# Local attention: PSUM evictions moved from ScalarE to VectorE, a second bank for transposes and normalisation, an entry wait moved, prep spread differently

### Which function is being tuned?

```python
def _layer(x, wqkv, qs, ksc, wo, ...):          # called twice; b=8, n=2048, 8 heads of 64
    h = shift_token(x)                          # second half of features shifted by one token
    q, k, v = split(h @ wqkv)                   # to heads
    q = l2norm(q) * qs
    k = l2norm(k) * ksc
    q, k = rotary_xpos(q, k)
    o = local_attention(q, k, v)                # windows of 512: own and previous window, masked softmax
    x = x + merge_heads(o) @ wo
    ...                                         # feed-forward block, untouched by the change
```

### What does the change do?

Four things in `phase_inner_attn`. The wait for the rotary tables moves from the entry of VectorE to the first instruction that reads them. The evictions of the q, k, v projections, and the squares for the norms, are VectorE instructions in place of ScalarE ones; the square is now the product of the PSUM value and its bf16 copy. The transposes of v alternate between banks 5 and 4, and the normalising matmuls between banks 2 and 3. The prep is dealt out 4 pieces per slot (16) with 5 left behind the last slot, in place of 6, 6, 6 and 3.

```diff
         v_ones = ph.op("vector", lambda e: e.memset(vTMl[:, :, :, 64:65], 1.0), inc="V")
-        ph.entry["vector"] = [("Lo", l_rc)]
...
-            s_ev = ph.op("scalar", lambda e, dst=dst: e.activation(
-                dst, pb[:, 4, :], AF.Copy), waits=[("T", tlast)], inc="S")
-            s_sq = ph.op("scalar", lambda e, c4=c4: e.activation(
-                b.sq[:, c4, :], pb[:, 4, :], AF.Square), inc="S")
-            st["b4"] = ("S", s_sq)
-            kw = [("S", s_sq)]
+            s_ev = ph.op("vector", lambda e, dst=dst: e.tensor_copy(
+                dst, pb[:, 4, :]), waits=[("T", tlast)], inc="V")
+            s_sq = ph.op("vector", lambda e, c4=c4, dst=dst: e.scalar_tensor_tensor(
+                b.sq[:, c4, :], pb[:, 4, :], 1.0, dst, ALU.mult, ALU.mult), inc="V")
+            st["b4"] = ("V", s_sq)
+            kw = [("V", s_sq)]
...
-            uw = [("V", v_a)]
+            uw = [("V", v_a), ("Lo", l_rc)]
...
-            s_ev = ph.op("scalar", lambda e: e.activation(
-                v_sb[:], pb[:, 4, :], AF.Copy), waits=[("T", tlast)], inc="S")
-            st["b4"] = ("S", s_ev)
+            s_ev = ph.op("vector", lambda e: e.tensor_copy(
+                v_sb[:], pb[:, 4, :]), waits=[("T", tlast)], inc="V")
+            st["b4"] = ("V", s_ev)
             for tt in range(4):
-                twaits = [("S", s_ev)] + b5_wait()
+                bk = 5 - (tt % 2)
+                twaits = [("V", s_ev)] + (b5_wait() if bk == 5 else b4_wait())
...
-                    pb[:, 5, 0:64].bitcast(BF16),
+                    pb[:, bk, 0:64].bitcast(BF16),
...
-                st["b5"] = ("V", vt)
+                if bk == 5:
+                    st["b5"] = ("V", vt)
+                else:
+                    st["b4"] = ("V", vt)
...
-            n_slots = 4
-            per_slot = (len(prep_left) + n_slots - 1) // n_slots if prep_left else 0
+            per_slot = 4 if prep_left else 0
...
-            v_nrm = None
+            v_nrm_b = {2: None, 3: None}
             for c in range(4):
+                bankn = 2 + (c % 2)
                 wts = [("V", v_rcl)]
-                if v_nrm is not None:
-                    wts.append(("V", v_nrm))
-                if c == 0:
+                if v_nrm_b[bankn] is not None:
+                    wts.append(("V", v_nrm_b[bankn]))
+                if c < 2:
...
-                    pb[:, 2, :], b.c_sel[0:8, c * 128:c * 128 + 128], lsumb,
+                    pb[:, bankn, :], b.c_sel[0:8, c * 128:c * 128 + 128], lsumb,
...
-                    qv2[:, qpar, c, :], qv2[:, qpar, c, :], pb[:, 2, :], ALU.mult),
+                    qv2[:, qpar, c, :], qv2[:, qpar, c, :], pb[:, bankn, :], ALU.mult),
...
+            v_nrm = max(v_nrm_b[2], v_nrm_b[3])
```

More of the change, by code:

```diff
@@ L988, in emit_v_chunk @@
             st["t_cast"] = tlast
-            s_ev = ph.op("scalar", lambda e: e.activation(
-                v_sb[:], pb[:, 4, :], AF.Copy), waits=[("T", tlast)], inc="S")
-            st["b4"] = ("S", s_ev)
+            s_ev = ph.op("vector", lambda e: e.tensor_copy(
+                v_sb[:], pb[:, 4, :]), waits=[("T", tlast)], inc="V")
+            st["b4"] = ("V", s_ev)
             for tt in range(4):
-                twaits = [("S", s_ev)] + b5_wait()
+                bk = 5 - (tt % 2)
+                twaits = [("V", s_ev)] + (b5_wait() if bk == 5 else b4_wait())
                 if qb == 0 and c4 == 0 and tt == 0:
                     twaits.append(("V", v_ones))
-                t_tr = ph.op("tensor", lambda e, tt=tt: e.transpose(
-                    pb[:, 5, 0:64].bitcast(BF16),
+                t_tr = ph.op("tensor", lambda e, tt=tt, bk=bk: e.transpose(
+                    pb[:, bk, 0:64].bitcast(BF16),
                     v_sb[:, tt * 128:tt * 128 + 128], b.c_id[:]),
                     waits=twaits, inc="T")
-                vt = ph.op("vector", lambda e, qb=qb, tt=tt, c4=c4: e.tensor_copy(
+                vt = ph.op("vector", lambda e, qb=qb, tt=tt, c4=c4, bk=bk: e.tensor_copy(
                     vTMl[:, qb * 4 + tt, 2 * c4:2 * c4 + 2, 0:64],
-                    pb[:, 5, 0:64].bitcast(BF16)),
+                    pb[:, bk, 0:64].bitcast(BF16)),
                     waits=[("T", t_tr)], inc="V")
                 st["v_tr"] = vt
-                st["b5"] = ("V", vt)
+                if bk == 5:
+                    st["b5"] = ("V", vt)
+                else:
+                    st["b4"] = ("V", vt)
         def prep_thunks(qb):
@@ L1146, in phase_inner_attn @@
                         wts.append(("S", le))
-                t_rn = ph.op("tensor", lambda e, c=c: e.matmul(
-                    pb[:, 2, :], b.c_sel[0:8, c * 128:c * 128 + 128], lsumb,
+                t_rn = ph.op("tensor", lambda e, c=c, bankn=bankn: e.matmul(
+                    pb[:, bankn, :], b.c_sel[0:8, c * 128:c * 128 + 128], lsumb,
                     start=True, stop=True), waits=wts, inc="T")
-                v_nrm = ph.op("vector", lambda e, c=c, qpar=qpar: e.tensor_tensor(
-                    qv2[:, qpar, c, :], qv2[:, qpar, c, :], pb[:, 2, :], ALU.mult),
+                v_nrm_b[bankn] = ph.op("vector", lambda e, c=c, qpar=qpar, bankn=bankn: e.tensor_tensor(
+                    qv2[:, qpar, c, :], qv2[:, qpar, c, :], pb[:, bankn, :], ALU.mult),
                     waits=[("T", t_rn)], inc="V")
             st["t_rn_prev"] = t_rn
+            v_nrm = max(v_nrm_b[2], v_nrm_b[3])
             for f in range(8):
```

### What did one profiled run look like?

How to read it: one execution, slowest core, us unless ns; L and a number is a source line. 1 busy time by engine, 2 the same in 40 slices (tenths; PEclk the granted TensorE clock), 3 DMA queues, 4 the chain that set the end, 5 groups by cost and what they waited for, 6 DMA issues and landing times. The chain is left out here.

```text
span 4980.5 us, 40340 instructions; the slowest of 8 cores (4955.7 to 4980.5 us)
## 1 busy us (share of the span) xinstructions
PE 3242.8 (65%) x10871; PEld 1112.8 (22%) x11024; DVE 1784.9 (36%) x1975; ACT 1358.1 (27%) x1591; POOL 198.1 (4%) x204
## 2 busy tenths in 40 slices
PE   2655764764764763266776879697566768696981
PEld 0211111111111211011221234243122212242430
DVE  2121772772772773422123231321231122313215
ACT  2212551551551553121221321111112222211111
POOL 0000001001001000000000001010000000010100
PEclk8777776777777776565675689799656655897995
DMA  4002003003003005100000036464000000363553
GB/s 104 1 0 22 1 1 34 1 1 34 1 1 34 1 1 106 25 0 0 1 1 1 9 43 77 64 79 61 1 0 0 1 0 1 43 74 39 75 67 118
DMA packets 268623, 139.44 MB, mean 28 GB/s; under 512 B 161760, under 2 KB 252000, under 8 KB 266368
## 3 DMA queue, kind: packets, MB, share of 16 engines
q0 software_dynamic: 255024, 98.88, 17.2%
q1 hardware_dynamic: 13392, 37.97, 2.3%
HBM read 218.80 MB, written 16.78 MB: 47 GB/s over the span
## 5 line engine op out<-in xcount | busy, mean ns | idle before, releaser
L643 DVE TENSOR_TENSOR tmp<-psD,sqbuf 128x1024 f32<-128x1024 f32 x512 | 627.2, 1225 | 141.2 <-PE psD L633 86.1
L652 ACT ACTIVATE PTbuf<-tmp 128x1024 bf16<-128x1024 f32 x512 | 541.1, 1057 | 390.8 <-DVE tmp L643 359.3
L633 PE MATMUL psD<-qTO,kT 64*128 64x512 bf16 x1024 | 353.2, 480 | 192.2 <-DVE tmp L643 107.7
L1092 ACT ACTIVATE PTA<-psA,s_cf 128x1024 bf16<-128x1024 f32 x224 | 249.6, 1114 | 549.5 <-PE psA L1080 520.5
L668 PE MATMUL psD<-PTbuf,vTM 128*65 128x512 bf16 x1024 | 352.6, 447 | 63.8 <-ACT PTbuf L652 48.0
L1247 PE MATMUL psF<-xhat,w1b 128*128 128x512 bf16 x1380 | 336.7, 385 | 63.8 <-DVE xhat L1221 59.9
L1253 PE MATMUL psF<-xhat,w1b 128*128 128x512 bf16 x1380 | 330.0, 379 | 1.5
L1288 PE MATMUL psF<-Gbuf,w2b 128*128 128x512 bf16 x1380 | 308.9, 383 | 13.6 <-DVE Gbuf L1263 8.5
L1263 DVE SCALAR_TENSOR_TENSOR Gbuf<-psF,s_b1i,gel 128x512 bf16<-128x512 f32 x176 | 132.2, 751 | 494.5 <-ACT gel L1260 494.5
L1112 DVE CAST lsumsA<-psA 1x512 bf16<-1x512 f32 x32 | 21.9, 686 | 718.7 <-PE psA L1106 718.7
L1066 PE MATMUL psA<-qv,kb 64*128 64x512 bf16 x448 | 256.8, 573 | 8.3 <-DVE x_res L1171 6.1
(11 more groups left out here) (200 smaller groups left out, 3093.3 us busy)
## 6 DMA issues: line engine op xcount, KB each, us to landing
w1b<-w1i POOLq DMA_DIRECT2D x88, 512.0 KB, 5.7
w2b<-w2p POOLq DMA_DIRECT2D x32, 704.0 KB, 7.7
x_res<-xT SPq DMA_DIRECT2D x1, 8192.0 KB, 30.0
wQ<-wqT POOLq DMA_DIRECT2D x32, 256.0 KB, 4.6
wP<-projT POOLq DMA_DIRECT2D x32, 256.0 KB, 4.5
xsave<-x_res SPq DMA_DIRECT2D x1, 8192.0 KB, 43.6
xo<-xsave SPq DMA_DIRECT2D x4, 2048.0 KB, 12.8
yT<-tmpo SPq DMA_DIRECT2D x4, 2048.0 KB
```

The lines of the kernel that those rows point to most:

```text
L633: tsm[par_h] = ph.op("tensor", lambda e, kc=kc, r0=64 * par_h, bank=bank, c=c: e.matmul(pb[:, bank, :], kT[r0:r0 + 64, c, kc * 128:kc * 12 ...
L643: v_addg[(kg, par_h, c)] = ph.op("vector", lambda e, par_h=par_h, bslot=bslot: e.tensor_tensor(tmp2[:, par_h * 2:par_h * 2 + 2, :], pb[:, ...
L652: s_expg[(kg, par_h, c)] = ph.op("scalar", lambda e, par_h=par_h, ptbase=ptbase: e.activation(pt[:, ptbase:ptbase + 2, :], tmp2[:, par_h * ...
L1092: s_expg[(kg, par_h, c)] = ph.op("scalar", lambda e, par_h=par_h, ptbase=ptbase: e.activation(pt[:, ptbase:ptbase + 2, :], pb[:, par_h * 2 ...
```

### How fast was the old version?

| what | value |
|---|---|
| time, median of 2 runs | 5011.98 us (4984.13 and 5039.82) |
| the profiled execution's own time | 4982.09 us |
| its span on the slowest core | 4980.5 us |
| TensorE (PE) busy | 3242.8 us, 65% of the span |
| VectorE (DVE) busy | 1784.9 us, 36% |
| ScalarE (ACT) busy | 1358.1 us, 27% |
| mean granted TensorE clock of that core | 0.742 |
| TensorE idle before L914, ended by the cast L896 | 76.9 us in 2 occurrences |
| TensorE idle before L914, ended by the cast L900 | 35.7 us in 6 occurrences |
| instructions of L914 | from 2058.6 us to 3995.8 us |

### Did it help?

Change in run time: -0.4%.

The kernel after took 4973.7 us (median of 43 runs, 4959.1 to 5105.97), the kernel before 4991.11 us (median of 42). The ratio is 0.996, 95% interval 0.9941 to 0.998: some 20 us faster, about half of what was forecast. Ratios here leave out the executions in which one die ran at a lower clock than the other; medians include them. The profiled execution of the kernel after took 4962.03 us, its span 4960.5 us against 4980.5 us.

A forecast was written before the change was run, and what follows sets the result against it. TensorE, in program order, was taken as bound by round trips through one bank to ScalarE or VectorE. Terms -29 - 19 - 19 + 22 + 5 = -40 us, from 4982 to about 4942; predicted 4945 us, range 4905 to 4995.

The forecast's parts named there:

- the dealing: Prep pieces dealt among the attention slots: moves work but removes none, since no prep overlaps the scores; 0 us.
- The entry wait: VectorE's 14.65 us wait at the attention phase's entry for tables read some 45 us later, removed twice: 29 us gained.
- The second banks: Two banks for v transposes and for normalising matmuls shorten TensorE's waits: 19 us gained on each, 38 us together.
- The transposes: Four transposes of a v chunk wait 0.55 us for each other's copy; two banks save 19 us over 32 chunks.
- the normalisation: Four normalising matmuls each wait about 1.0 us for the preceding multiply; two banks save 19 us over 8 blocks.
- The evictions on VectorE: Projection reads moved from ScalarE: 22 us lost over 64 groups, plus some 5 us queuing behind output copies at slot heads.
- The rival: In both attention phases a fuller TensorE gets clock 0.60, not 0.62, costing 30 us; no chance of its own given.

### Why the forecast had the direction right and the size wrong

**The main cause.** The change made the kernel 20 us faster (ratio 0.996, interval 0.9941 to 0.998) and not 40, because the new dealing of the prep, one of its four parts, cost about 24 us. With everything of the change except the dealing, the attention phases took 1555.7 us against 1579.9 us, and the ratio was 0.988. The forecast had put the dealing at 0, since it moves work and removes none, and no prep overlaps the scores. That was the step that failed: equal work took longer at its new place.

**How the dealing costs.** The order of the matmuls on TensorE sets at which of its two clock levels (1.2 and 2.4 GHz) they run. In the kernel before, three of the four v projections stand behind the output matmuls of the last head pair with no rotary piece between, and the granted clock is 0.98 over the 10 us that hold the first two: the eight matmuls of the first take 2.24 us. The 4, 4, 4, 4+5 dealing puts five rotary pieces in between, in which TensorE is busy 4.75 of 20 us; the clock stays at 0.50 and the same matmuls take 3.24 us. Over all blocks the projections' busy time rose from 245.5 to 265.7 us in the change and fell back to 250.6 us when only the dealing was undone. The idle time fell by 8 us at the same time, 5 of them before the matmuls that read the squares. These fit the order too: in place of two slots of a block only one then starts with a q or k projection, whose eviction queues behind the output copies on VectorE.

A kernel that kept the change but set the v pieces directly behind the outputs (4, 4, 9, 4) took 0.9861 of the time of before; of its lead of 23.7 us in the phases over the change 12 are the v pieces and some 10 idle time, as no rotary piece heads a slot. The dealing put alone into the kernel before lengthened the phases by 11.6 us in the trace, too little for its timing to show (1.0007, 0.9967 to 1.0047): with the rest of the change it costs about twice that. The larger part of that difference is idle time: undoing the dealing in the change takes away 8.1 us of it, adding it to the kernel before brings 0.5 us. There the evictions are on ScalarE and do not queue behind the output copies. That this is the reason was not isolated.

The Trainium skill, page "TensorE: Matmul & The Clock Gate", section "Part 1: The HAM clock gate", says that by default the clock is at the lower level and that matmul activity releases it. The rotary stretch at 0.50 and the projections behind the outputs at 0.98 agree with that. The score stretches do not: see the last section.

**The entry wait: forecast 29 us, measured about 16.** VectorE's wait for the rotary tables did go, and TensorE's idle time at the two entries fell from 76.9 to 51.1 us. The wait was only moved, to an instruction on the critical chain that runs 64 times, and asking for tables that have landed long ago costs 0.07 us each time, 4.5 us. With this part alone the projections were also busy 5.3 us longer (250.8 against 245.5 us), for a reason that stays open, and the phases took 9.4 us more. Its ratio was 0.995 (0.9906 to 0.9993).

**The second banks: forecast 38 us, measured 53.** With one bank put back the attention phases were 52.8 us longer, 44.0 of them idle time. The transposes gained a little more than forecast (idle time before them 85.6 to 49.7 us, of which 13 us came back before the next projection, which now waits for the last copy), the normalisation about as forecast (its waits for the multiply 24.6 to 6.4 us).

**The evictions on VectorE: forecast 27 us lost, measured 35.** With them back on ScalarE the phases were 35.5 us shorter. The idle time of 21 us in it is the part that the forecast had priced, at 27: the pair of reads takes 0.69 and 0.69 us in place of 0.60 and 0.60, the second waits for the first, and both queue behind output copies. The Trainium skill, page "VectorE: DVE Perf Modes", section "The TRN2 errata — SBUF-src ops pay a fixed extra latency per instruction", has formulas for a read of PSUM that give, as an estimate for 512 elements, 0.66 us on VectorE and 0.57 us on ScalarE; the traces show 0.69 and 0.60, the same order and distance. The forecast had no term for the rest, 14.6 us more busy time for the same matmuls. Half of it are the projections: the eight q and k projections of a block took 19.6 us in place of 18.3 us, 8 us over six blocks. That the longer gaps between them keep the clock down is likely, but no run isolates it.

**The sum.** Everything but the dealing was forecast to gain 40 us. In the kernel without the dealing the phases took 22.7 us less than before (1555.7 against 1578.4 us) and the entry 26 us less, together 48 us. The dealing took 24 of them back, and 24 us are left, near the 20 that were timed. The terms of the forecast erred both ways: the banks gained 15 us more, the entry 13 less, the evictions cost 8 more. The parts are not additive either: measured one by one, 9.4 us for the moved wait, -52.8, +35.5 and +24.2 make the phases 16 us longer, where the traces show 1.5 us. These 15 us are not explained.

**The rival.** The forecast's strongest way to end slower was that a fuller TensorE is granted less clock. The runs speak against it: over 200 us of the first phase the granted clock was 0.62 before and after, and with the second banks taken away and the phases 53 us longer, TensorE's busy time was not shorter but 8.7 us longer (projections 268.1 us against 265.7). The clock did take back a part of the gain, but for the larger part through the order of the work.

### What carries over to other kernels?

Where the engine's clock has two levels, the order of its work can be part of the cost even when nothing is added or removed. Here the projections were cheap directly behind the dense output matmuls, and dear behind round trips with little TensorE work. Price a reordering by the mean duration of each group at its new neighbours, not at zero, and look at what heads each queue. And change one thing at a time: one line of this change took back 24 us of the 48 that the rest had gained.

### What was not expected of the hardware?

- Full occupation does not bring the full clock. In the score stretch of the kernel before, TensorE is busy 22.5 of 23 us at a granted clock of 0.51 (bounds and length in us, then busy us and instructions of TensorE, its weight loads, VectorE, ScalarE and GpSimd, the granted clock, and DMA):

```profile
2470.00:2493.00 23.00, 22.52 (x60) 6.91 (x61) 0.45 (x2) 8.91 (x8) 0.00 (x0) 0.51 0.00 1
```

  The projections right behind it get 0.98 while busy half of the time (5.22 of 10 us). The score stretch differs in its matmuls, many of which use 64 rows or one row of the array, or 65 columns, instead of 128; whether that is the reason was not tried. The Trainium skill, page "TensorE: Matmul & The Clock Gate", section "Part 1: The HAM clock gate", would have it at the higher level after sustained matmuls; here the measurement decides.
- A wait on a semaphore whose value was reached long before costs 0.07 us on VectorE when it stands between two dependent instructions (0.24 to 0.31 us of idle time).
- On VectorE the square from PSUM times a bf16 copy takes 0.69 us, no longer than the plain copy, while the multiply of two operands with a per-partition scale (L955 of the kernel after) takes 0.75 us.
